# Output products of the first two groups moved between the third group's solve steps, with weight-cutting steps and layer-norm steps reordered around them

## What was changed

The products of `output` with groups 0 and 1 leave the end of the stage: they stand between the third group's solve steps, where two fillers stood at each place, and only the products with group 2 stay behind `on_turn(4)` and `on_turn(5)`. The turned rows of the third group and the last output get PSUM banks of their own. The number of fillers changes in four places (12 to 6 in front of the second group's solve; 2 to 3 in two places of the third's; 24 to 14 and 6 to 0 behind the read-out). Means and cuts of weight pieces 8, 10, 11, 12 move ahead on VectorE and ScalarE, that of piece 13 moves to the end of GpSimd's list. The residual's deviation is taken for two tiles at a time instead of four, apart from the one that the layer's own norm needs, and the first tile's scaling and quantisation stand ahead of the last four tiles' normalisation.

```diff
--- before.py
+++ after.py
@@ -40,7 +40,7 @@
 CH2 = 4 * 512
 EARLY = UN * 4
 BY_ACT = (0, 1, 2, 9, 13)
-HIGHS = (0, 1, 2, 3, 4, 5, 6, 7, 9, 8, 10, 13, 11, 12, 14, 15)
+HIGHS = (0, 1, 2, 3, 4, 5, 6, 7, 8, 9, 10, 11, 13, 12, 14, 15)
 
 
 class Tile:
@@ -550,6 +550,7 @@
         sqo_done, r2_done, rr_done, on_done = sem("sqo_done"), sem("r2_done"), sem("rr_done"), sem("on_done")
         onT_ready, onh_done, onl_done = sem("onT_ready"), sem("onh_done"), sem("onl_done")
         out_ready, res_done, mv_done, rs_done = sem("wo_ready"), sem("res_done"), sem("mv_done"), sem("rs_done")
+        rx_done = sem("rx_done")
 
 
         GATE_AT = {s: (s - 25) // 2 for s in range(25, 37, 2)}
@@ -563,16 +564,19 @@
                 order.append(("gate", GATE_AT[s]))
             if s in (24, 42):
                 order.append(("n2", s // 42))
-        order += [("n2", 2)] + [("on", i) for i in range(6)] + \
-                 [("out", i) for i in range(4)]
+        order += [("n2", 2)] + [("on", i) for i in range(4)] + [("out", i) for i in range(3)]
         place = {item: m for m, item in enumerate(order)}
         released = {"conv": conv_done, "v": v_copied, "gate": gs_done, "n2": n2t_copied, "on": onl_done, "out": res_done}
 
+        apart = {("on", 4): gram[1], ("on", 5): sol[1], ("out", 3): small}
+
         def bank(kind, k):
-            return ring[place[kind, k] % 3]
+            return apart[kind, k] if (kind, k) in apart else ring[place[kind, k] % 3]
 
         def claim(pe, kind, k):
 
+            if (kind, k) in apart:
+                return apart[kind, k]
             m = place[kind, k]
             if m >= 3:
                 before, j = order[m - 3]
@@ -863,16 +867,21 @@
                         mm = pe.transpose(out[:, tt * P:(tt + 1) * P], on[:, j * HALF + tt * P:j * HALF + (tt + 1) * P], ident)
                     mm.then_inc(onT_ready, 1)
 
-                def output(i):
-                    pe.wait_ge(onl_done, 5 + i // 2)
-                    pe.wait_ge(s_wol, 1)
-                    out = claim(pe, "out", i)
-                    for tt in range(2):
-                        tok = slice((2 * i + tt) * P, (2 * i + tt + 1) * P)
-                        for g in range(NG):
-                            mm = split_mm(out[:, tt * D:(tt + 1) * D], onTh[:, g, tok], onTl[:, g, tok], woh[:, g, :],
-                                          wol[:, g, :], g == 0, g == NG - 1)
-                    mm.then_inc(out_ready, 1)
+                def output(i, tt, groups):
+
+                    if tt == 0 and 0 in groups:
+                        pe.wait_ge(onl_done, 3 + i // 2)
+                        pe.wait_ge(s_wol, 1)
+                        claim(pe, "out", i)
+                    if 2 in groups:
+                        pe.wait_ge(onl_done, 5 + i // 2)
+                    out = bank("out", i)
+                    tok = slice((2 * i + tt) * P, (2 * i + tt + 1) * P)
+                    for g in groups:
+                        mm = split_mm(out[:, tt * D:(tt + 1) * D], onTh[:, g, tok], onTl[:, g, tok], woh[:, g, :],
+                                      wol[:, g, :], tt == 0 and g == 0, tt == 1 and g == NG - 1)
+                    if tt == 1 and 2 in groups:
+                        mm.then_inc(out_ready, 1)
 
                 def keep_running(n):
 
@@ -903,7 +912,6 @@
                     pe.wait_ge(cut.s_xn, t + 1)
                     if t == 0:
                         pe.wait_ge(cut.prm_loaded, 32)
-                        pe.wait_ge(on_done, 2 * NG)
                     if t >= 4:
                         pe.wait_ge(cut.s_ln, t - 3)
                     for k in range(KT):
@@ -915,7 +923,7 @@
                 pe.wait_ge(qe_done, 2)
                 keep_running(8)
                 n2_turn(2)
-                keep_running(12)
+                keep_running(6)
                 solve(1, 0, 0)
                 keep_running(2)
                 solve(1, 0, 1)
@@ -937,21 +945,33 @@
                 on_turn(2)
                 on_turn(3)
                 keep_running(20)
-                for k in range(3):
-                    for j in range(2):
-                        solve(2, k, j)
-                        keep_running(2)
+                solve(2, 0, 0)
+                keep_running(3)
+                solve(2, 0, 1)
+                keep_running(3)
+                solve(2, 1, 0)
+                output(0, 0, (0, 1))
+                solve(2, 1, 1)
+                output(0, 1, (0, 1))
+                solve(2, 2, 0)
+                output(1, 0, (0, 1))
+                solve(2, 2, 1)
+                output(1, 1, (0, 1))
                 read_out(2, 0)
-                keep_running(2)
+                output(2, 0, (0, 1))
                 read_out(2, 1)
-                keep_running(24)
+                output(2, 1, (0, 1))
+                keep_running(14)
+                output(3, 0, (0, 1))
+                output(3, 1, (0, 1))
                 on_turn(4)
-                keep_running(6)
+                for i in range(2):
+                    for tt in range(2):
+                        output(i, tt, (2,))
                 on_turn(5)
-                output(0)
-                output(1)
-                output(2)
-                output(3)
+                for i in range(2, 4):
+                    for tt in range(2):
+                        output(i, tt, (2,))
                 for t in range(NT):
                     turn_x(t)
 
@@ -1164,28 +1184,30 @@
                 cut_high(6)
                 first(2, 1)
                 cut_high(7)
+                cut_high(8)
                 cut_average(9)
                 third(2, 0)
                 cut_center(9)
                 third(2, 1)
                 cut_high(9)
+                cut_high(10)
+                cut_high(11)
                 square_out(2, 0)
                 square_out(2, 1)
-                cut_high(8)
-                cut_high(10)
                 cut_average(13)
+                on_high(4)
                 cut_center(13)
+                on_high(5)
                 cut_high(13)
-                on_high(4)
-                on_high(5)
-                cut_high(11)
                 cut_high(12)
-                for t in range(4):
-                    affine_x(t)
+                affine_x(0)
+                affine_x(1)
                 cut_high(14)
+                affine_x(2)
+                affine_x(3)
+                cut_high(15)
                 for t in range(4, NT):
                     affine_x(t)
-                cut_high(15)
 
             @block.gpsimd
             def _(pool):
@@ -1233,12 +1255,16 @@
                     pool.wait_ge(r2_done, 2 * g + j + 1)
                     pool.tensor_tensor(rr[:, j], r2[:, j], mhalf[:], ALU.pow).then_inc(rr_done, 1)
 
+                def twice_deviation(i):
+
+                    pool.wait_ge(mv_done, i + 1)
+                    c = slice(2 * i, 2 * i + 2)
+                    ch(pool.tensor_scalar(rx[:, c], mv[:, c, 1], 1.0 + EPS, EPS * EPS, ALU.mult, ALU.add))
+                    pool.tensor_tensor(rx[:, c], rx[:, c], mhalf[:, 0:2], ALU.pow).then_inc(rx_done, 1)
+
                 def deviation(i):
 
-                    pool.wait_ge(mv_done, i + 1)
                     c = slice(4 * i, 4 * i + 4)
-                    ch(pool.tensor_scalar(rx[:, c], mv[:, c, 1], 1.0 + EPS, EPS * EPS, ALU.mult, ALU.add))
-                    pool.tensor_tensor(rx[:, c], rx[:, c], mhalf[:, 0:4], ALU.pow).then_inc(rs_done, 1)
                     ch(pool.tensor_tensor(rs[:, c], mv[:, c, 1], epsc[:], ALU.add))
                     pool.tensor_tensor(rs[:, c], rs[:, c], mhalf[:, 0:4], ALU.pow).then_inc(rs_done, 1)
 
@@ -1286,11 +1312,15 @@
                 rms(2, 0)
                 rms(2, 1)
                 cut.center(pool, 12)
+                twice_deviation(0)
+                twice_deviation(1)
+                cut.center(pool, 14)
+                by_input(0)
+                twice_deviation(2)
+                twice_deviation(3)
+                deviation(0)
+                deviation(1)
                 cut.low_step(pool, 13)
-                deviation(0)
-                cut.center(pool, 14)
-                deviation(1)
-                by_input(0)
 
             @block.vector
             def _(v):
@@ -1466,22 +1496,20 @@
                         n = ch.mark(v.bn_stats(st[:, t], w12[:].rearrange("p a n -> p (a n)")[:, t * D:(t + 1) * D]))
                     ch.wait(n)
                     v.bn_aggr(mv[:, 2 * i], st[:, 2 * i])
-                    n = v.bn_aggr(mv[:, 2 * i + 1], st[:, 2 * i + 1])
-                    if i % 2:
-                        n.then_inc(mv_done, 1)
+                    v.bn_aggr(mv[:, 2 * i + 1], st[:, 2 * i + 1]).then_inc(mv_done, 1)
 
                 def row(t):
                     return w12[:].rearrange("p a n -> p (a n)")[:, t * D:(t + 1) * D]
 
                 def twice_normalised(i):
 
-                    v.wait_ge(rs_done, 2 * i + 1)
```

(37 more changed lines are left out.)

## The computation

```python
def gated_delta_rule(q, k, v, g, beta):
    def step(S, inp):
        qt, kt, vt, gt, bt = inp
        S = S * jnp.exp(gt)
        delta = (vt - kt @ S) * bt
        S = S + kt[:, None] * delta[None, :]
        return (S, qt @ S)
...
o = gated_delta_rule(q, k, v, g, beta)
gg = (hidden_states @ Wg).reshape(B, T, H, -1)
o_n = o * jax.lax.rsqrt(jnp.mean(o * o, axis=-1, keepdims=True) + NORM_EPS) * norm_w
o_n = o_n * jax.nn.silu(gg)
return o_n.reshape(B, T, -1) @ Wo
...
def _div_clamp_fp8(x, scale):
    y = jnp.clip(x.astype(jnp.float32) / scale, -FP8_MAX, FP8_MAX)
...
ln_out = _ln(hidden_states, ln_w, ln_b)
q = _fp8_linear_pertensor(ln_out, wq, wq_scale, q_in_scale).reshape(b, s, g, hpg, d)
q = _ln(q, qln_w, qln_b)
...
x = _layernorm(x + _L0_attn_ref(x, ...), axis=-1)
x = _layernorm(x + _L0_xattn_ref(x, ctx_2048, ...), axis=-1)
x = _layernorm(x + _L0_ffn_ref(x, ...), axis=-1)
```

## Baseline

| what | value |
|---|---|
| median of 3 runs | 863.07 us (858.68 to 863.58) |
| the profiled execution: its own time | 861.65 us |
| its span in the trace | 859.9 us |
| PE busy | 731.1 us (85%) |
| DVE busy | 656.9 us (76%) |
| ACT busy | 508.7 us (59%) |
| POOL busy | 411.8 us (48%) |
| mean granted TensorE clock | 0.936 of full speed |

### Its profile

How to read it: one execution, slowest core, us unless ns; L and a number is a source line. 1 busy time by engine, 2 the same in 40 slices (tenths; PEclk the granted TensorE clock), 3 DMA queues, 4 the chain that set the end, 5 groups by cost and what they waited for, 6 DMA issues and landing times.

```text
span 859.9 us, 19160 instructions
## 1 busy us (share of the span) xinstructions
PE 731.1 (85%) x6974; PEld 486.8 (57%) x6974; DVE 656.9 (76%) x1251; ACT 508.7 (59%) x1521; POOL 411.8 (48%) x452
## 2 busy tenths in 40 slices
PE   3699788788786996477889999999999879999996
PEld 1255355455564664244556665656565647777775
DVE  4979799587879948679998889898989884544343
ACT  4499666544459465577767768686877632422221
POOL 1844363354453365566746666676667681000000
PEclk9999899988898759699999999999999989999999
DMA  6021101510292500212500000000003000000000
GB/s 207 5 72 20 35 10 20 96 20 14 61 290 67 157 26 1 98 51 89 213 1 2 2 0 1 0 0 0 1 1 106 1 1 2 7 7 13 6 7 13
DMA packets 59271, 36.98 MB, mean 43 GB/s; under 512 B 41184, under 2 KB 50240, under 8 KB 59200
## 3 DMA queue, kind: packets, MB, share of 16 engines
q1 hardware_dynamic: 59200, 36.03, 15.2%
HBM read 30.99 MB, written 5.03 MB: 42 GB/s over the span
## 4 chain that ended last, share of the span: by engine, by line
PE 32%; DVE 12%; ACT 5%; POOL 4%; issue 4%; DVEq 0%; POOLq 0%; ACTq 0%
POOL rq L2244 3%; DVE qn L2344 3%; PE ptb L1955 3%; PE ptb L2042 3%; PE scb L2042 2%; PE scb L1925 2%; PE pjB L1900 2%; PE pv L1945 2%; PE pjC L1914 2%; PE vb L1900 2%; PE pjC L1900 2%; PE pjA L2017 2%; PE pjC L2017 2%; PE pjA L1900 2%; ACT sq L2100 2%
## 5 line engine op out<-in xcount | busy, mean ns | idle before, releaser
L2244 POOL TENSOR_TENSOR rq<-rq,mhalf 128x4 f32<-128x4 f32 x96 | 107.0, 1114 | 7.5
L1210 POOL TENSOR_TENSOR acc<-acc,far 128x488 f32<-128x488 f32 x54 | 58.0, 1076 | 101.2 <-DVE acc L1361 101.1
L1361 DVE SCALAR_TENSOR_TENSOR acc<-ring,cw,acc 128x504 f32<-128x504 f32 x108 | 79.1, 734 | 21.3 <-ACT far L999 19.9
L719 PE MATMUL ring<-region 128*128 128x512 f16 (+1 forms) x156 | 54.1, 362 | 25.4 <-DVE acc L1361 13.9
L998 ACT ACTIVATE acc<-ring,cw 128x512 f32<-128x512 f32 x54 | 36.9, 684 | 57.3 <-PE ring L721 56.5
L2305 POOL TENSOR_TENSOR gs_xq<-gs_xq,spare 128x1 f32<-128x1 f32 x8 | 1.5, 192 | 123.3 <-DVE gs_xq L2498 123.3
L2243 POOL TENSOR_TENSOR rq<-ms,epsw 128x4 f32<-128x4 f32 x96 | 22.7, 236 | 75.3 <-ACT sq L2100 74.6
L720 PE MATMUL ring<-region 128*128 128x512 f16 (+1 forms) x156 | 54.0, 360 | 0.0
L721 PE MATMUL ring<-region 128*128 128x512 f16 (+1 forms) x156 | 53.9, 360 | 0.0
L2114 ACT ACTIVATE qT<-pjA,prm 128x512 f32<-128x512 f32 x32 | 24.9, 778 | 42.3 <-PE pjA L1914 42.3
L2479 DVE SCALAR_TENSOR_TENSOR region<-pjC,gs_xq 128x176 f32<-128x176 f32 (+1 forms) x40 | 16.0, 433 | 38.9 <-ACT gs_xq L2196 38.5
(11 more groups left out here) (348 smaller groups left out, 2298.4 us busy)
## 6 DMA issues: line engine op xcount, KB each, us to landing
region<-in_w SPq DMA_DIRECT2D x8, 512.0 KB, 4.8
region<-in_wproj SPq DMA_DIRECT2D x8, 512.0 KB, 5.8
region<-in_wu SPq DMA_DIRECT2D x4, 704.0 KB, 6.6
gs_xq<-in_w SPq DMA_DIRECT2D x4, 640.0 KB, 5.7
kq<-in_w SPq DMA_DIRECT2D x4, 512.0 KB, 7.8
region<-in_wd SPq DMA_DIRECT2D x4, 512.0 KB, 5.6
ud_dram<-region SPq DMA_DIRECT2D x48, 32.0 KB, 1.7
Ue<-ud_dram SPq DMA_DIRECT2D x3, 512.0 KB, 3.3
```

Of the source, the lines that this page charges most:

```text
L719: pe.matmul(out, stat_h, mov_h, start=start, stop=False)
L1210: pool.tensor_tensor(a[:, :, 3:], a[:, :, 3:], f[:, :, 0:T - 3], ALU.add).then_inc(summed, 1)
L1361: i = v.scalar_tensor_tensor(dst, src, cw[:, c, 3 - tap:4 - tap], dst, ALU.mult, ALU.add)
L2244: pool.tensor_tensor(rq[:, c], rq[:, c], mhalf[:], ALU.pow).then_inc(rq_done.sem, 1)
```

## Timing with the edit

The kernel now needs 0.87% more time.

The changed kernel took 870.96 us (median of 16 runs, 865.92 to 874.34), the kernel before 863.91 us (16 runs): a ratio of 1.0087 with a 95% interval of 1.0061 to 1.0112. It is slower by about 7 us.

A forecast was written before the change was run, and what follows sets the result against it. The prediction took the third group's steps at half clock and the chain behind the read-out as the bounds. Tail 3 us plus solve steps 4 us made 7 us off 863, about 856 us, range 848 to 867 us.

The forecast's parts named there:

- the blocks in place of the fillers hold the clock for some of the slow steps, and 6 us come back: Third group's solve steps: longer product blocks should hold the clock for some steps, returning about two thirds of 9.4 us.
- six slow steps in the kernel before, 9.4 us: Third group's solve from 294.7 us: six steps, each 1.57 us longer than at full clock, 9.4 us in all.
- ScalarE's longer list takes 2 us of that back: ScalarE, ahead of the squares: its longer list takes back 2 of the solve steps' 6 us, leaving 4 us net.
- the mean ahead of the copies makes TensorE wait longer: VectorE, third group: the mean ahead of the copies lengthens TensorE's wait where the clock fell; no size of its own.
- the tail gains 3 us: Behind the read-out: two thirds of the output products leave, 5.0 us, less 2 us for scaling order and later turn.
- the rest is unchanged: Outside the tail and the solve steps, the rest of the kernel is unchanged.
- on the other side stand 866 us: Longer wait drops the clock or fewer fillers leave the second group at 0.50; slow steps lengthen 0.4 us; about 866 us.

## Afterwards

### Why the prediction was wrong

**Main cause.** The change brought none of the slow solve steps back to full clock and made their stretch longer. A mean of weights now stands on VectorE ahead of the copy that TensorE waits for. The wait ahead of the third group's second solve step grew from 0.97 to 4.59 us, and the steps behind it started 3.0 us later. The clock fell to 0.50 there as it had before, so that six steps instead of five ran at 1.2 GHz, each with a longer block behind it: 3.6 us more. In the profiled execution three steps of the second group ran at 1.2 GHz too, 4.3 us; the tail gave 1.5 us back, and an earlier start hid 2.6 us.

That the unfilled wait costs the third group its clock is shown by filling it: with 22 fillers there instead of 3 the changed kernel went from 1.0087 to 0.9984 of the kernel before, and with 12 instead of 6 fillers ahead of the second group on top, to 0.9925. No run put these fillers elsewhere, so the filled gap and the added matmuls are not told apart. The kernel before loses its clock at the same place, so this loss is not the change's alone; the shares of the 7 us above are read from one execution, and no time confirms each of them. With the mean behind the copies the wait was short again and the kernel took 1.0055 (1.0026 to 1.0084). Moving the output products was not the loss: with them put back the kernel took 1.0114.

**Predicted: the blocks in place of the fillers hold the clock for some of the slow steps, and 6 us come back.** This is the step that failed, with the wrong sign. No step ran faster; one more ran slow, and each slow step grew with its block from 4.53 to 4.95 us, start to start. The stretch from the second solve step to the read-out's end rose from 24.8 to 28.4 us. It is not the block that decides: with the wait ahead of it filled, the same blocks kept the granted clock at 1.00 and the stretch took 16.1 us. And the blocks were not needed: in the kernel before, five more fillers in its wait of 0.97 us were enough for two fillers between the steps to hold 1.00, in 14.9 us. The prediction also counted six slow steps in the kernel before, 9.4 us; its trace has five, 7.9 us at 1.57 us each.

**Predicted: ScalarE's longer list takes 2 us of that back.** It took nothing in the changed kernel: ScalarE's last square began at 324.84 us, 0.04 us after the read-out's end. With both waits filled it began 0.9 us after it.

**Predicted: the mean ahead of the copies makes TensorE wait longer.** The direction was right, and the term was left out of the sum. It is 3.0 us: 1.3 us of the mean and its scaling, and 1.65 us because the weight step behind it takes 3.05 us instead of 1.40 us while GpSimd centres the piece whose mean has just come. With the mean behind the copies the wait fell from 4.59 to 1.51 us, and it was the weight step behind the mean's new place that took 3.05 us. The Trainium skill, "SBUF — State Buffer", section "Who interferes with whom", says that VectorE and GpSimd contend only for a pair of ports that they share, and that it is an exclusive lock; the trace agrees, 3.05 us beside the centring and 1.40 us away from it.

**Predicted: the tail gains 3 us.** Right in kind, too large in size. From the last low cut to VectorE's end, the stretch that the prediction took, it gained 1.0 us (24.8 instead of 25.8 us), and from the read-out's end 1.5 us (36.4 instead of 37.9 us). The quantisation of the first tile started 25.0 us after the read-out's end instead of 30.3 us, with the same wait for its scaling (2.22 and 2.23 us). Of these 5.3 us, 3.7 us were lost again behind it: the last four tiles' double norm now stands there, 1.55 us and a wait of 0.38 us, and the write of the layer's own norm takes 4.48 us in place of 2.67 us, beside a weight cut on GpSimd. With the products and the fillers behind the read-out put back, the first part shrinks to 2.1 us and the stretch from the read-out's end takes 39.6 us. With both waits filled the first part is 3.7 us, and nothing is left: 37.9 us, and 37.9 us in the kernel before with its wait filled.

**Predicted: the rest is unchanged, and on the other side stand 866 us.** The other side was named rightly: the wait drops the clock, and six fillers fewer leave the second group slow. Its price was too low. The second group cost 4.3 us in the profiled execution, and its clock fell or stayed low in three of the four profiled executions with 6 fillers, and in none of the four with 12. With 12 fillers as the only change the time did not measurably improve (1.0091, 1.0052 to 1.0130), so it is not shown that these 4.3 us count in the changed kernel's median; a gain is seen only where the third group keeps its clock (0.9984 to 0.9925, with intervals that just overlap). How often 6 fillers lose the clock, and why, stays open.

**At equal clock the change is still no gain.** With both waits filled the changed kernel took 0.9925, and the kernel before with its wait filled 0.9867; the intervals (0.9897 to 0.9954, 0.9818 to 0.9916) just overlap. In the trace the stretch from the third group's elimination to the stage's end takes 111.9 and 106.8 us. Of the difference 3.1 us are the later copy, 1.1 us the longer blocks (the steps follow each other after 2.75 us with a block and 2.53 us with two fillers), and most of the rest a stop of 0.66 us inside one step.

### What to carry to other kernels

Where TensorE's clock sits at half in a stretch in which TensorE is never idle, look at the wait ahead of that stretch and fill it; five filler matmuls gave this kernel 1.3%, more than any reordering here. Before moving work ahead of a copy that TensorE waits for, add its own time and that of what it releases on other engines, and check whether the wait that results lies in front of work behind which the clock stays low. Useful work in place of fillers is worth only what it takes off the end of the chain, and costs its extra length at every step where TensorE is the bound.

### What the runs showed of the hardware

In the third group the clock fell at small waits: at those of 0.97, 1.51, 3.95, 4.59 and 4.64 us it fell to 0.50, and at 0.27 us it did not. The length of the wait alone does not sort the cases. In the second group stops of 0.5 to 0.8 us inside the steps left the clock at 1.00, and so did one of 1.19 us in the kernel before:

```profile
249.53 1.29 PE L844 MATMUL gram<-w,uo_ln 64*64 64x32 f32 x37 [1.19 <-issue]
```

Ahead of the second group's solve, six fillers and a wait of 0.78 us were followed by steps at 1.00 in one execution, and six fillers and a wait of 0.76 us by steps at 0.50 in another.

Once at 0.50, the third group's steps did not raise the clock, although the profile shows TensorE busy without a gap, for 28.4 us in the changed kernel; in each kernel that lost it there, it rose only in the row of fillers behind the read-out. In the second group of the changed kernel it rose earlier, at 258.9 us, behind eight turns and two fillers in a row; with the mean moved the same row did not raise it. The Trainium skill, "TensorE: Matmul & The Clock Gate", Part 1, says that the gate is set by how busy the engine has been recently. The traces agree as far as the falls in and behind waits go, but through the 28.4 us that the profile counts as busy the clock stayed at 0.50.
